# Bands blocks of a two-axis state-space model: compact decays and a masked Gram matrix

**Profiler page.** How to read it: one execution, slowest core, us unless ns; L and a number is a source line. 1 busy time by engine, 2 the same in 40 slices (tenths; PEclk the granted TensorE clock), 3 DMA queues, 4 the chain that set the end, 5 groups by cost and what they waited for, 6 DMA issues and landing times.

```text
span 1085.8 us, 47657 instructions
## 1 busy us (share of the span) xinstructions
PE 955.8 (88%) x20374; PEld 563.1 (52%) x20374; DVE 850.2 (78%) x1362; ACT 780.4 (72%) x1520; POOL 350.1 (32%) x391
## 2 busy tenths in 40 slices
PE   4899888899888988898899989998899989799995
PEld 2455545555454544554555545554555545458862
DVE  5689787888977887888889878987698877775464
ACT  3788787887778877878878788887789876433331
POOL 8611131131221401311313223113123123575375
PEclk9899999999999999999999999999999999899997
DMA  3403101100111101011001011011011002256631
GB/s 76 152 16 101 33 16 36 42 17 15 23 35 34 38 3 33 17 36 43 17 15 32 25 34 38 3 35 34 17 42 37 15 15 81 62 144 171 155 76 40
DMA packets 111754, 50.36 MB, mean 46 GB/s; under 512 B 85752, under 2 KB 104504, under 8 KB 111544
## 3 DMA queue, kind: packets, MB, share of 16 engines
q1 hardware_dynamic: 98072, 41.54, 14.8%
q0 software_dynamic: 3072, 3.15, 1.1%
q10 hardware_dynamic: 10400, 2.62, 1.1%
HBM read 24.66 MB, written 10.49 MB: 32 GB/s over the span
## 4 chain that ended last, share of the span: by engine, by line
PE 50%; issue 17%; ACT 14%; DVE 12%; POOL 4%; DMA 1%; SPq 0%; ACTq 0%; DVEq 0%; POOLq 0%
PE ybank L1121 9%; PE ring L1026 8%; PE ring L1101 4%; PE ring L1060 4%; ACT em L1493 3%; PE oss L1136 3%; PE ring L1046 3%; DVE em L1939 3%; PE ring L978 2%; PE ring L1037 2%; PE oss L1139 2%; POOL xs L656 2%; DVE yt L1946 2%; POOL zs L656 2%; ACT gs L1575 2%
## 5 line engine op out<-in xcount | busy, mean ns | idle before, releaser
L1939 DVE TENSOR_TENSOR em<-em,gs 128x1536 f32<-128x1536 f32 (+1 forms) x192 | 300.3, 1583 | 11.5 <-ACT em L1493 10.7
L1493 ACT ACTIVATE em<-ring 128x512 f32<-128x512 f32 x480 | 248.8, 598 | 25.2 <-PE ring L1101 20.9
L1121 PE MATMUL ybank<-em,xdt 64*32 64x64 f32 (+1 forms) x12288 | 180.1, 237 | 26.5 <-issue 25.3
L1121 PEld LDWEIGHTS ybank<-em,xdt 64*32 64x32 f32 x12288 | 150.5, 105 | 88.1 <-issue 60.4
L597 POOL TENSOR_TENSOR ysq<-yg 128x512 f32<-128x512 f32 x72 | 84.5, 1173 | 279.3 <-DVE yg L1959 279.3
L1101 PE MATMUL ring<-rt,lt 128*64 128x512 bf16 x960 | 145.6, 392 | 20.2 <-ACT em L1493 11.7
L1967 DVE TENSOR_TENSOR on<-oss,rr 128x256 f32<-128x256 f32 x96 | 40.4, 421 | 79.3 <-ACT rr L1510 74.4
L604 POOL TENSOR_TENSOR x_t<-on,x_b 128x256 f32<-128x256 f32 x48 | 41.7, 869 | 182.1 <-DVE on L1967 182.1
L1946 DVE SCALAR_TENSOR_TENSOR yt<-xs,col,ybank 128x256 f32<-128x256 f32 x192 | 83.1, 474 | 21.2 <-PE ybank L1121 21.1
L1101 PEld LDWEIGHTS ring<-rt,lt 128*64 128x64 bf16 x960 | 44.4, 109 | 105.3 <-issue 41.3
L604 POOL TENSOR_TENSOR x_b<-on,x_b 128x256 f32<-128x256 f32 x48 | 35.0, 730 | 194.4 <-DVE on L1967 194.4
(11 more groups left out here) (311 smaller groups left out, 1816.2 us busy)
## 6 DMA issues: line engine op xcount, KB each, us to landing
x_b<-x_t SPq DMA_DIRECT2D x48, 128.0 KB
rt<-wcat SPq DMA_DIRECT2D x64, 96.0 KB, 2.1
cm<-bc SPq DMA_DIRECT2D x24, 224.0 KB, 2.6
rt<-lt SPq DMA_DIRECT2D x120, 24.0 KB
sorted_y<-yt ACTq DMA_DIRECT2D x10, 256.0 KB
sorted_x<-h_b SPq DMA_DIRECT2D x4, 512.0 KB, 4.4
cw<-in_L_conv_t_cw SPq DMA_DIRECT2D x6, 320.0 KB
cw<-in_L_conv_b_cw SPq DMA_DIRECT2D x6, 320.0 KB, 3.3
```

Of the source, the lines that this page charges most:

```text
L1121: mm = pe.matmul(ybank[QUAD * q:QUAD * (q + 1), ab, to:to + hi - lo], xdt[m % 2][rows, 8 * (i % 2) + 4 * first + q, r, :], em[rows, p % EM ...
L1493: emptied(act.activation(em[:, p % EM_SLOTS, :, HALF * j:HALF * (j + 1)], o.rearrange("p (h t) -> p h t", h=HEADS), ACT.Exp), "seg", n, i, ...
L1939: dve.tensor_tensor(e, e, gs[n % 2][:, i:i + 1, 0:wide].to_broadcast([P, HEADS, wide]), ALU.mult).then_inc(s_w, 1)
```

**Starting point.**

| | us |
|---|---|
| time, median of 3 runs (1089.27 to 1094.29) | 1092.32 |
| span of the profiled execution | 1085.8 |
| TensorE (PE) busy | 955.8 (88%) |
| VectorE (DVE) busy | 850.2 (78%) |
| ScalarE (ACT) busy | 780.4 (72%) |
| GpSimd (POOL) busy | 350.1 (32%) |
| granted TensorE clock, mean | 0.984 |

**Reference program.**

```python
def mamba2(x, Win, conv_w, conv_b, dt_bias, A_log, D, gnorm, Wout):
    zxbcdt = x @ Win                       # z 128 | x 128, B 16, C 16 | dt 8 heads
    ...                                    # causal convolution of 4 taps over x, B, C, then silu
    dt = softplus(dt + dt_bias)
    dA = exp(dt * -exp(A_log))
    xdt = xh * dt[..., None]
    def step(h, inp):
        dA_t, xdt_t, B_t, C_t = inp
        h = dA_t[:, :, None, None] * h + xdt_t[..., None] * B_t[:, None, None, :]
        return (h, einsum('bhpn,bn->bhp', h, C_t))
    ...
    y = (ys + D * xh) * silu(z)
    return rmsnorm(y, gnorm) @ Wout
for i in range(6):
    x = x + mamba2(rmsnorm(x), time weights i)     # along time, per band
    x = x + mamba2(rmsnorm(x), bands weights i)    # along bands, per time
```

**Change tried.** In bands blocks the exponents are made in a compact form: one exponent per (later position t of 16, source token, head), so 16 x 128 columns for the whole block instead of 8 x 2 x 512. `spread_dt` makes them straight from `dta` in four ring banks by fp32 products with masks (`later`) and a bf16 product that sets the far entries; `exps_spread` takes the four exponentials. `mask_gram` copies the Gram matrix with four activations that take all four banks together and scale by a 0/1 column, so that all but the 16 x 16 diagonal blocks become zero. `weigh_spread` multiplies the compact exponentials (repeated over four groups) with the masked Gram matrix (repeated over eight heads). The cumulative sums, their split, their transposes, the row DMAs and `decays` remain for time blocks only. `spread_dt` stands on TensorE behind the Gram products, the next block's mean product and the turn of x; `exps_spread` stands on ScalarE behind the Gram copy and the roots of the next block. To make room, `yt` and a second `parts` are dropped (`add_skip` writes into `yg`), the templates share a tile with one compact buffer, the other lies in `em`, and `w3s` is loaded after the last `spread_dt` into the masks' space.

```diff
-BLOCKS = ((LL, LH, HH), (LL, HH))
+BLOCKS = (LL, LH, HH)
...
+    def fixed(self, name, n):
+        for j in range(RING):
+            self.turn[name, n, j] = (j, self.count[j])
+            self.count[j] += 1
...
-        sp.dma_start(w3s[:], a["w3"].rearrange("e h c -> h e c")).then_inc(s_gw, 16)
...
-                    target_rows(n)
+                    if kind(n) == 0:
+                        target_rows(n)
...
+            q, count = turn["spread", LAST, RING - 1]
+            sp.wait_ge(s_full[q], count + 1)
+            sp.dma_start(w3s, a["w3"].rearrange("e h c -> h e c")).then_inc(s_ew, 16)
             dense_weights()
-            q, count = turn["seg", LAST, NPAIR - 1, HH]
-            sp.wait_ge(s_full[q], count + 1)
...
+            def spread_dt(n):
+                if n == NBATCH:
+                    pe.wait_ge(s_const, n_const[4])
+                pe.wait_ge(s_dta, n + 1)
+                for g in range(RING):
+                    o = take("spread", n, g)
+                    pe.matmul(o.rearrange("p (t c) -> p t c", c=P), posh[:], farm[:, 4 * g:4 * g + 4].rearrange(
+                        "p (t o) -> p t o", o=1).to_broadcast([P, 4, P]), start=True, stop=False, skip_group_check=True)
+                    for t in range(max(4 * g, 1), 4 * g + 4):
+                        mm = pe.matmul(o[:, P * (t - 4 * g):P * (t - 4 * g + 1)], later[:, t - 1, :], dta[:],
+                                       start=False, stop=(t == 4 * g + 3), skip_group_check=True)
+                    filled(mm, "spread", n, g)
...
             def decays(n, i):
+                if kind(n):
+                    return
...
                 if more:
-                    sum_dt(n)
+                    if kind(n) == 0:
+                        sum_dt(n)
                     project_raw(n)
...
-                    turn_parts(n)
+                    if kind(n) == 0:
+                        turn_parts(n)
...
                     mean(n + 1, 0)
                 if more:
                     turn_x(n, 0)
+                    if kind(n):
+                        spread_dt(n)
                     decays(n, 0)
                     decays(n, 1)
...
+            def exps_spread(n):
+                if n % 2:
+                    act.wait_ge(s_y, NPAIR * (n - 1))
+                elif n == NBATCH:
+                    act.wait_ge(s_rep, 4 + NPAIR)
+                else:
+                    act.wait_ge(s_w, NPAIR * (n - 3))
+                for g in range(RING):
+                    o = filled("spread", n, g)
+                    emptied(act.activation(ec[n % 2].rearrange("p (c t) -> p c t", t=BANDS)[:, :, 4 * g:4 * g + 4],
+                                           o.rearrange("p (t c) -> p c t", c=P), ACT.Exp), "spread", n, g)
...
+            def mask_gram(n):
+                act.wait_ge(s_w, NPAIR * (n - 1))
+                for j in range(4):
+                    filled("gram", n, j)
+                to = gs[n % 2][:].rearrange("p a b -> p (a b)")[:, 0:NPAIR * T].rearrange(
+                    "p (j m v t) -> p j m v t", j=4, m=4, v=4)
+                of = rings[:, :, 0:2 * T].rearrange("p j (m v t) -> p j m v t", m=4, v=4)
+                for v in range(4):
+                    ins = act.activation(to[:, :, :, v, :], of[:, :, :, v, :], ACT.Copy, scale=own[:, v:v + 1])
+                ins.then_inc(s_gram, 4)
+                act.wait_ge(s_gram, 4 * n + 4)
+                for j in range(4):
+                    act.nop().then_inc(s_read[j], 1)
...
                 if n + 1 < NBLOCK:
                     rstd_of(n + 1, 0)
+                if more and kind(n):
+                    exps_spread(n)
                 if more:
                     exps(n, 0)
...
+            def weigh_spread(n, i):
+                p = NPAIR * n + i
+                if i == 0:
+                    for g in range(RING):
+                        q, count = turn["spread", n, g]
+                        dve.wait_ge(s_read[q], count + 1)
+                dve.wait_ge(s_gram, 4 * n + i // 2 + 1)
+                dve.wait_ge(s_y, em_free(n, i))
+                every = [P, 2, HEADS, HALF // BANDS, BANDS]
+                dve.tensor_tensor(
+                    slot_of(p).rearrange("p (m h v t) -> p m h v t", m=2, h=HEADS, t=BANDS),
+                    ec[n % 2][:, 2 * T * i:2 * T * (i + 1)].rearrange("p (m h o t) -> p m h o t", m=2, o=1, t=BANDS
+                                                                      ).to_broadcast(every),
+                    gs[n % 2][:].rearrange("p a b -> p (a b)")[:, T * i:T * (i + 1)].rearrange(
+                        "p (m o v t) -> p m o v t", m=2, o=1, t=BANDS).to_broadcast(every),
+                    ALU.mult).then_inc(s_w, 1)
...
             def add_skip(k, c):
...
+                if m >= 2:
+                    dve.wait_ge(s_o, m - 1)
...
-                if more:
-                    split_cum(n)
+                if more and kind(n) == 0:
+                    split_cum(n)
...
-                if more:
+                if more and kind(n) == 0:
                     rows_of_cum(n)
```

More of the change, by code:

```diff
@@ L79, in kind, with nth, before_time @@
     return pass_of(k) % 2
+def nth(n):
+    return NBATCH * (n // (2 * NBATCH)) + n % NBATCH
+def before_time(n):
+    return n - 1 if n % NBATCH else n - NBATCH - 1
 class Turns:
@@ L93, in seg @@
     def seg(self, k, i):
-        if k < NBLOCK:
-            for blk in BLOCKS[kind(k)]:
+        if k < NBLOCK and kind(k) == 0:
+            for blk in BLOCKS:
                 self.take("seg", k, i, blk)
+    def fixed(self, name, n):
+        for j in range(RING):
+            self.turn[name, n, j] = (j, self.count[j])
+            self.count[j] += 1
     def one(self, name, n, c=0):
@@ L141, in ring_turns @@
         t.seg(k, 7)
-        t.one("cum", n)
+        if kind(n) == 0:
+            t.one("cum", n)
         t.two("x", n, 1)
         t.two("x", n, 0)
-        t.one("parts", n)
+        if kind(n) == 0:
+            t.one("parts", n)
         t.two("bc", n)
@@ L148, in ring_turns @@
         t.two("z", n, 1)
-        t.four("gram", n)
+        if kind(n) == 0:
+            t.four("gram", n)
+        else:
+            t.fixed("gram", n)
         t.one("mean", n + 1, 0)
+        if kind(n):
+            t.four("spread", n)
         t.seg(n, 0)
@@ L180, in build @@
         turn, ring_total = ring_turns()
-        ring = [ctx.enter_context(nc.psum_tensor(f"ring{i}", [P, CK], F32)) for i in range(RING)]
+        rings = ctx.enter_context(nc.psum_tensor("ring", [P, RING, CK], F32))
+        ring = [rings[:, i, :] for i in range(RING)]
         xtb = ctx.enter_context(nc.psum_tensor("xtb", [P, CK], F32))
@@ L190, in build @@
         identb = sb("identb", [P, P], BF16)
-        tri = [sb("tri_time", [P, P]), sb("tri_bands", [P, P])]
+        tri = sb("tri", [P, P])
+        later = sb("later", [P, BANDS - 1, P])
+        posh = sb("posh", [P, P], BF16)
+        farm = sb("farm", [P, BANDS], BF16)
+        own = sb("own", [P, HALF // BANDS])
         lows = sb("lows", [P, P])
@@ L233, in build @@
         dta = sb("dta", [P, P])
-        rest = sb("rest", [P, P])
-        parts = [sb(f"parts{s}", [P, NPAIR, HALF], BF16) for s in range(2)]
+        rest = dtn
+        parts = sb("parts", [P, NPAIR, HALF], BF16)
         lt = sb("lt", [P, 2, 2, NPAIR, HALF], BF16)
@@ L241, in build @@
         xdt = [sb(f"xdt{u}", [P, 2 * HEADS, 2, 2 * HD]) for u in range(2)]
-        yt = [sb(f"yt{u}", [P, 4 * T]) for u in range(2)]
         yg = [sb(f"yg{u}", [P, 2, 2 * T]) for u in range(2)]
@@ L335, in build @@
         w2s = [by_expert(t[:].rearrange("p a t -> p (a t)")[:, 0:HE * HID]) for t in (h_t, h_b)]
-        w3s = sb("w3s", [P, E, C])
+        w3s = later[:].rearrange("p j s -> p (j s)")[:, 0:E * C].rearrange("p (e c) -> p e c", c=C)
         target = x_b[:, 0:TOK // 2].bitcast(BF16).rearrange("p (e t) -> p e t", e=E)
@@ L344, in build @@
         xturn = [yg[u][:].rearrange("p a t -> p (a t)") for u in range(2)]
-        yout = [t[:].rearrange("p (i c) -> p i c", c=C) for t in yt]
+        yout = [eca[:, CK * u:CK * (u + 1)].rearrange("p (i c) -> p i c", c=C) for u in range(2)]
         picked = [t[1][:, 0:2 * NSP * C].rearrange("p (k t c) -> p k t c", k=2, c=C) for t in (xs, zs)]
@@ L455, in token_rows, with slot_of, em_free, spread_or_cum @@
                 :, 8 * half + first:8 * half + first + count, :]
-        def rt_dmas(n):
-            return 2 * len(BLOCKS[kind(n)])
         def rt_count(n):
-            return 16 * sum(rt_dmas(m) for m in range(n + 1))
+            return 16 * 2 * len(BLOCKS) * (nth(n) + 1)
+        def slot_of(p):
+            return emf[:, 1024 * (p % EM_SLOTS):1024 * (p % EM_SLOTS + 1)]
+        def em_free(n, i):
+            if kind(n) == 0 and n and n % (2 * NBATCH) == 0 and i < EM_SLOTS:
+                return NPAIR * (n - 1) + (6, 7, 8, 8)[i]
+            return NPAIR * n + i - EM_SLOTS + 1
+        def spread_or_cum(n):
```

(63 more changed lines are left out.)

65 lines of the change are left out of this document (29 added, 36 removed).

**Predicted.** TensorE, VectorE and ScalarE were taken to share the bound. VectorE work 2.1 plus idle time 2.0 minus seam 1.9 gave 2.2 us, times 12 blocks about 26 us: 1,067 us forecast, range 1,045 to 1,094.

**Outcome.** Run time went up by 3.5%.

| | before | after |
|---|---|---|
| time, us | 1092.09 (4 executions) | 1133.19 (4 executions) |
| ratio, 95% interval | | 1.0346, 1.0295 to 1.0398 |
| span of the profiled execution | 1085.8 | 1122.3 |
| its mean granted TensorE clock | 0.984 | 0.979 |

The ratio rests on three executions after the change: 1124.08, 1130.84 and 1135.54 us, with mean granted clocks of 0.979, 0.969 and 0.966; the first is the profiled one. The fourth, 1142.76 us at a mean clock of 0.960, lies over 1.5% above the fastest and is left out, so the experiments are held against 1130.84, the median of the three.

A forecast was written before the change was run, and what follows sets the result against it.

The forecast's parts named there:

- 2.2 us less: Net forecast per bands block: 2.1 + 2.0 - 1.9 us, times 12 blocks about 26 us.
- the two savings: Per bands block: 2.1 us of VectorE work removed, and 2.0 us from VectorE's idle time.
- The seam: Between blocks: Gram banks freed together and first weighing waiting for four exponentials, not two (1.2 us); 1.9 us lost in all.
- TensorE's balance: Per bands block: TensorE loses 32 products of 392 ns, overlapped in pairs, and gets 19 others; perhaps 1.5 us less.
- VectorE's 2.1 us: Per bands block: VectorE loses the split of the sums and the copies of their rows (0.74 us); most counted.
- The 2.0 us from idle time: Part of VectorE's 8.3 and 5.7 us idle per interval goes, as normalisation and roots no longer queue behind exponentials.
- The way named for the other side: Weighing slowed by repeated operands and 16-element runs, say to 1,845 ns: adds 50 us, about 1,116 us; slower overall 0.16.
- Start and end: Kernel's start and end: fewer masks to build, the last expert weights loaded later; counted as nothing.

**Why the prediction was wrong.**

I forecast 1,067 us; it took 1,133. The main cause is the seam between blocks, the stretch from the first copy of the Gram matrix to the first weighing: the compact form puts 19 products on TensorE in one piece there. In the trace they take 4.3 us, and the seam grew from about 4.9 us to 8.6 us (second bands blocks: from 5.0 to 8.5 at the full clock, 10.2 where it fell). Over 11 bands intervals the seams cost 45.0 us more, and the stretches behind them gave back 13.3 us. How far this is shown: with idle products filling TensorE's waits, leaving the whole compact step out (products, exponentials and the wait for them) took 29 us off, where the change had cost 39. But the idle products had added 24 us themselves, and the step left out without them was not run. With 11 of the 15 fp32 products of each step left out the kernel took 1,123 us, 8 less: the seams became 18.6 us shorter, and most of that was lost elsewhere. So that the products are the main part of the step's price rests on the traces.

For each bands interval I forecast 2.2 us less, and it became 3.1 us longer. Of these 5.3 us the seam has 2.2 (4.1 on average in place of 1.9) and the two savings 2.9 (1.2 in place of 2.1 and 2.0); the small rest stands ahead of the seam. Both steps failed.

- **The seam (allowed 1.9 us; it cost 3.6 and more).** This term failed. I counted four exponentials instead of two and a little for the banks, and no price at all for the products that feed them. Each fp32 product is two instructions and two weight loads: a run of four products takes 0.89 us, 0.22 us a product. To this came 1.45 us in the seam shown in which the next block's mean product waited until all four Gram banks came free together; as it had often started late before, its start moved by 0.8 us on average. That price I could not isolate: with copies released one by one the time did not change, as the mean product's bank was among the last copied.
- **TensorE's balance (perhaps 1.5 us less).** Too large. In the two intervals read its busy time rose, from 32.69 to 33.38 and from 31.07 to 32.56 us, but in part at the lower clock; over the bands intervals wholly at the full clock it fell from 31.3 to 31.0 us. I had priced the 32 products taken away at half of 392 ns, 6.3 us; the 384 of 12 blocks had been busy 57.1 us (145.6 less the 88.5 that stay), so 4.8 us a block. They ran in pairs and were spread through the block; the new ones run one after another, ahead of the output product and the first mixing. That TensorE's line counts more than the wait for the exponentials is borne out by two runs, both at a lower clock than the kernel after (0.947 to 0.960), so that their times alone do not show it. With a weighing that waits for no exponential the time stayed at 1,130 us, and bands intervals at the full clock were 1.5 us shorter. With the step moved ahead of the raw projection the time rose to 1,151 us: the 3.2 and 4.5 us that the seams gave back came back as 3.5 and 4.5 us where the products then stood.
- **VectorE's 2.1 us (most of it counted).** This step failed too. The work did go: VectorE was busy 1.1 and 2.0 us less. But it was then idle 12.0 and 12.1 us an interval where it had been 8.3 and 5.7. In the interval read, the convolution's first tap on VectorE, which had followed the split of the sums at once, now waits 1.96 us for ScalarE.
- **The 2.0 us from idle time.** ScalarE did lose more than 5 us an interval, but only 1.2 us an interval came back between first weighing and next convolution. More than half of that (7.3 of the 13.3 us) is TensorE's idle time with no wait to show for it, which was shorter there, 4.7 us instead of 12.0; no run ties this to the change. Normalisation waits for roots even more than before (87.6 us in all against 74.4).
- **The way named for the other side**, slower weighing, did not happen: 1,319 and 1,357 ns against 1,321.
- **Start and end (counted as nothing)** were 3.3 and 2.3 us longer in the traces; no run took these apart.

The granted clock is a second, smaller cause. TensorE has two levels here, 2.4 and 1.2 GHz, and the lower took 17.1 us of 22 intervals after the change and 6.8 before. A second bands interval took 39.15 us at a mean clock of 0.96 and 37.49 at 1.00. The execution with a mean clock of 0.979 took 1,124 us, those with 0.969 and 0.966 took 1,131 and 1,136, while the kernel before, in 14 executions, took 1,087 to 1,096 at 0.973 to 0.982: some 32 us of the loss stand at a like clock, and 7 or so go with the clock, an estimate from these runs. With TensorE's waits filled by idle products the clock was 0.978 to 0.984, and the kernel was slower still, 1,154 us, since those products cost time themselves. In these records the granted share is 1.0 or 0.5 of full speed and nothing else. That agrees with the two states, 2.4 and 1.2 GHz, that the Trainium skill tells of ("TensorE: Matmul & The Clock Gate", Part 1: The HAM clock gate).

**What to carry to other kernels.**

Price what a compact form puts in as carefully as what it takes out, and above all where it stands: here 4.3 us of TensorE's products in one piece between two blocks outweighed 5 us of ScalarE and up to 2 us of VectorE saved inside them. Count small fp32 products by their spacing in a row of the same shape (0.22 us each here). Where engines are close to balance, ask which of them the saved work had kept waiting: here what was taken from ScalarE and VectorE turned for the most part into idle time, as TensorE's line through the seam became longer.

**What the hardware showed that I had not expected.**

- Small fp32 products are dear. The eight instructions of four of them started 0.11 us apart (0.89 us for eight), so a 128 x 128 x 128 product takes 0.22 us. The Trainium skill gives a weight load as its columns over 1.2 ("TensorE: Matmul & The Clock Gate", LDWEIGHTS (loading the stationary operand)): 107 ns for 128 columns, so 213 ns for a product with two loads, an estimate from that page. The trace is near it, with 0.22 us, but does not show that the loads set the rate: the three fp32 products of 512 columns that filled a wait took 2.68 us from their start to the next product's (438.94 to 441.62), so 0.89 us each, four times as much for four times the columns.
- The granted clock moved with small edits: 0.966 to 0.979 after the change, 0.955 to 0.958 where the first weighing waited for nothing, 0.947 to 0.960 with the step moved, 0.978 to 0.984 with TensorE's waits filled. A single stretch does not tell when it falls. After the change, TensorE was busy 5.77 of 8.61 us behind one seam and 5.80 of 8.61 behind another; in the stretch that followed, the clock stayed at 1.00 in the first case and was 0.62 in the second (windows: stretch, length, busy us of TensorE, its weight loads, VectorE, ScalarE and GpSimd, then the clock):

```profile
132.21:140.82 8.61, 5.77 (x259) 3.89 (x258) 8.61 (x11) 2.84 (x5) 2.16 (x2) 1.00 0.23 59
140.82:149.82 9.00, 7.42 (x185) 4.34 (x186) 7.53 (x15) 4.48 (x11) 1.20 (x2) 1.00 0.10 9
434.39:443.00 8.61, 5.80 (x255) 3.91 (x254) 8.61 (x11) 2.84 (x5) 2.16 (x2) 1.00 0.27 58
443.00:452.00 9.00, 7.94 (x172) 4.74 (x174) 5.44 (x11) 3.15 (x8) 1.17 (x2) 0.62 0.10 9
```

- TensorE also stops, mostly in the midst of a run of like products, with nothing that the profile's waits show: 20.5 us in sum after the change, 34.6 before, 36.5 with the step moved, 37.1 with 11 of the 15 products left out (70 to 900 us). They did not grow with the change. The DMA records tell what they go with. The queue of kind "instruction" moves packets of 16 KiB, and every one of these stops ends 1.2 to 1.7 us after one of them has landed: all 37 before, all 23 after, and all 224 in the eight traces, where only 6 to 10% of TensorE's other waits do. The likely reading is that TensorE waits there for its own instructions; no run varied this alone. One of them, whose packet landed at 441.95, and the queue in the page of the kernel after:

```profile
443.17 0.34 PE L1165 MATMUL ybank<-em,xdt 64*32 64x64 f32 x13 [1.48 <-issue]
...
q8 instruction: 161, 2.64, 1.0%
```
